# Macaron block with retention: x transposed by the load, and attention within a chunk by halves

**Trace summary.** The page is one execution under the profiler, slowest core; times in us unless marked ns, Lnnn a source line. Parts: engine busy times, 40 slices in busy tenths (PEclk is TensorE's granted clock), DMA queues, the critical chain, the costliest instruction groups (busy, mean ns, idle before and its releaser), DMA issues.

```text
span 41.6 us, 1217 instructions; the slowest of 8 cores (40.4 to 41.6 us)
## 1 busy us (share of the span) xinstructions
PE 36.7 (88%) x433; PEld 28.1 (68%) x433; DVE 26.6 (64%) x86; ACT 20.2 (49%) x56; POOL 19.1 (46%) x40
## 2 busy tenths in 40 slices
PE   1999999999999999999799999999999897976400
PEld 1241798778899544689588989898989674853200
DVE  0000606128998899889969999492747499877600
ACT  0009444532760079999999430647262656171300
POOL 4820050985199999999369200005050634034000
PEclk9999999999999999999999999999999999999995
DMA  0279689989500000000000000000000000003021
GB/s 0 12 172 321 77 240 263 278 252 329 217 16 0 0 0 0 0 0 16 0 8 8 0 0 16 0 0 0 16 0 0 0 0 0 8 10 116 0 82 44
DMA packets 2310, 2.60 MB, mean 62 GB/s; under 512 B 384, under 2 KB 1792, under 8 KB 2304
## 3 DMA queue, kind: packets, MB, share of 16 engines
q1 hardware_dynamic: 1584, 1.72, 16.8%
q10 hardware_dynamic: 720, 0.80, 6.8%
HBM read 2.26 MB, written 0.26 MB: 61 GB/s over the span
## 4 chain that ended last, share of the span: by engine, by line
PE 84%; DVE 4%; issue 3%; ACT 2%; DVEq 0%
PE bank L835 10%; PE bank L700 10%; PE bank L790 8%; PE bank L841 6%; PE bank L855 6%; PE bank L782 5%; PE bank L737 5%; PE bank L745 5%; PE bank L753 4%; PE bank L762 3%; PE bank L796 3%; PE bank L866 2%; PE bank L822 2%; ACT y_t L376 2%; PE bank L705 2%
## 5 line engine op out<-in xcount | busy, mean ns | idle before, releaser
L257 POOL TENSOR_TENSOR sgr<-sg,rstd 128x256 f32<-128x256 f32 x3 | 1.8, 616 | 7.9 <-DVE rstd L567 7.9
L547 DVE TENSOR_TENSOR probs<-bank,causal 128x512 f32<-128x512 f32 x8 | 5.0, 682 | 0.4 <-PE bank L782 0.4
L700 PE MATMUL bank<-const-bfloat16-1.0 128*128 128x512 bf16 x10 | 4.2, 576 | 0.8 <-PEq L1015 0.8
L835 PE MATMUL bank<-v_o,probs 128*64 128x33 f32 x128 | 4.5, 224 | 0.0
L835 PEld LDWEIGHTS bank<-v_o,probs 128*64 128x64 f32 x128 | 4.1, 138 | 0.3 <-issue 0.2
L790 PE MATMUL bank<-wvg,x1t_o 128*128 128x512 f32 x8 | 3.6, 592 | 0.0
L264 POOL TENSOR_TENSOR xb<-x,mu_b 128x128 f32<-128x128 f32 x4 | 1.8, 454 | 3.8 <-DVE x L589 3.8
L855 PE MATMUL bank<-wo_t,y_t 128*128 128x128 f32 x16 | 2.7, 288 | 0.6 <-ACT y_t L376 0.6
L198 POOL TENSOR_TENSOR xm_o<-x_o,bn_o 128x256 f32<-128x256 f32 x2 | 1.2, 615 | 4.3 <-DVE bn_o L457 4.3
L449 DVE TENSOR_SCALAR neg_im<-front_im_t 128x128 f32<-128x128 f32 x1 | 0.2, 227 | 4.3 <-DMA front_im_t<-front_im 4.3
L347 ACT ACTIVATE v_o<-bank,iv_o 128x256 f32<-128x256 f32 x4 | 1.7, 471 | 2.7 <-PE bank L790 2.7
(11 more groups left out here) (132 smaller groups left out, 95.0 us busy)
## 6 DMA issues: line engine op xcount, KB each, us to landing
tab_p<-keys_pre SPq DMA_DIRECT2D x1, 512.0 KB, 8.9
x_p<-x_pre SPq DMA_DIRECT2D x1, 256.0 KB, 6.4
wvg<-w_vg SPq DMA_DIRECT2D x1, 256.0 KB, 7.7
cos_sin<-turns ACTq DMA_DIRECT2D x1, 256.0 KB, 9.1
out<-res SPq DMA_DIRECT2D x4, 64.0 KB, 1.6
wqk<-w_qk ACTq DMA_DIRECT2D x1, 192.0 KB, 6.6
front_im_t<-front_im ACTq DMA_DIRECT2D x1, 128.5 KB, 3.5
front_re_t<-front_re SPq DMA_DIRECT2D x1, 128.0 KB, 3.3
```

The costliest lines, as they stand in the source:

```text
L257: tt(sgr[:, t, :, :], sg[:, t, :, :], rstd[:, t, :].rearrange("p (h o) -> p h o", o=1).to_broadcast([128, HEADS, VAL]), ALU.mult).then_inc ...
L547: tt(probs[:, pair, r, :, :, :], ps_sc[pair][r].rearrange("p (t f i) -> p t f i", t=2, f=2), causal[:].rearrange("p (o u i) -> p o u i", o ...
L700: mm(ps[:], bright[:, 0:128], bright, start=True, stop=True)
L835: mm(ps_o[t][i:i + QUERIES, h * VA:(h + 1) * VA], probs[:, pair, r, n, f, i:i + QUERIES], v_o[:, t, h, :], start=(h == 0), stop=True, skip ...
```

**Starting point.**

- time, median of 3: 43.17 us (42.95 to 43.27)
- profiled execution: 43.3 us, span of its slowest core 41.6 us
- busy share of the span: PE 88%, VectorE 64%, ScalarE 49%, GpSimd 46%
- chain of waits: PE 84%, VectorE 4%, ScalarE 2%
- busy from 12 to 20 us: PE 8.0 us, VectorE 7.3, GpSimd 7.7, ScalarE 5.3
- granted clock of TensorE: 1.00 up to 36 us, 0.89 behind it
- loads: 2.1 MB, done by about 12 us
- steps on one chunk's o: squares 0.39 us, head sums 0.42, weights 0.17, root 0.21, inverse 0.20, gate scaled (GpSimd) 0.62, gated (VectorE) 0.42

**Reference program.**

```python
x = L0_attn_x                                    # (4, 1024, 128)
x = x + 0.5 * ffn(layernorm(x))                  # ffn: fft, w_freq, real of ifft, + bias
x = x + attn(layernorm(x))
x = x + 0.5 * ffn(layernorm(x))

def attn(x):                                     # 8 heads, key 16, value 32
    q, k, v, g = x @ wq, x @ wk * KEY_DIM ** (-0.5), x @ wv, x @ wg
    qr = q * cos + _rotate_every_two(q) * sin
    kr = k * cos + _rotate_every_two(k) * sin
    qk = jnp.einsum('bhik,bhjk->bhij', qr, kr) * mask[None]   # causal, decays with i - j
    qk = qk / jnp.clip(jnp.abs(qk.sum(-1, keepdims=True)), 1.0, None)
    out = jnp.einsum('bhij,bhjd->bihd', qk, vr)
    out = out * jax.lax.rsqrt(jnp.mean(out * out, axis=-1, keepdims=True) + EPS)
    return (jax.nn.silu(g) * out.reshape(b, s, VALUE_DIM)) @ wo
```

**Patch.**

- x of the own tokens and of the tokens before comes a second time by DMA, already transposed on the host; TensorE's transposes and ScalarE's copies of x are gone, and two of the ten idle products.
- A chunk's scores are computed by halves of its tokens: early keys against all queries (the part for late queries goes to columns of its own, which need no mask) and late keys against late queries. The quarter of early queries and late keys, all zeros under the mask, is not computed. In every second chunk the halves lie in swapped partitions, so the host orders the tokens so and orders the output back.
- VectorE masks two heads' banks in one operation, the two diagonal quarters alone; ScalarE copies the unmasked quarter.
- The weighing is one 64x64 product for each diagonal quarter, and one for the quarter off the diagonal, which stands behind the state's product.
- The gate is multiplied onto o first (VectorE), and the normalisation's factor second (GpSimd), for all four chunks.
- The order of work on all engines, and the PSUM banks, are laid out anew. In code that is cut here, ScalarE's order is changed alike and GpSimd makes the causal mask in five operations.

```diff
-CHUNK = 128
+CHUNK, HALF = 128, 64
...
-        probs = sb("probs", [128, 2, QUAD, 2, 2, CHUNK])
+        diag, off = sb("diagonal", [128, 2, 2, 2, 2, 2, HALF]), sb("off_diagonal", [128, 2, 2, 2, 2, HALF])
...
+        rows_early, rows_late = [slice(0, HALF), slice(HALF, CHUNK)], [slice(HALF, CHUNK), slice(0, HALF)]
+        sc_bank = [[4, 5, 0, 1], [2, 3, 6, 7]]
+        slot = [[int(sc_bank[p][r] > sc_bank[p][r ^ 1]) for r in range(QUAD)] for p in range(2)]
+
+        def diag_col(n, f):
+            return 2 * CHUNK * n + f * HALF
+
+        def two_banks(pair, j):
+
+            lo, hi = sorted(sc_bank[pair][2 * j:2 * j + 2])
+            return psum[:].rearrange("p (s n c) -> p s n c", s=8, n=2)[:, lo:hi + 1:hi - lo, :, :]
...
+            sp.dma_start(xt_o[:], x_own_t).then_inc(s_xto, 16)
...
-            def gate_scaled(t):
-                pool.wait_ge(s_sg, t + 1)
+            def gated_scaled(t):
+                pool.wait_ge(s_og, t + 1)
                 pool.wait_ge(s_rstd, t + 1)
-                tt(sgr[:, t, :, :], sg[:, t, :, :],
+                tt(heads(y[:, t, :]), og[:, t, :, :],
                    rstd[:, t, :].rearrange("p (h o) -> p h o", o=1).to_broadcast([128, HEADS, VAL]),
-                   ALU.mult).then_inc(s_sgr, 1)
+                   ALU.mult).then_inc(s_y, 1)
...
             constants_set()
             centered(x_o, xm_o, bn_o, 0, s_xo0, s_bn1o, s_xmo)
+            biased(xm_o, xhb_o, 0, s_xmo, s_xhbo)
             centered(x_o, xm_o, bn_o, 1, s_xo1, s_bn1o, s_xmo)
-            biased(xm_o, xhb_o, 0, s_xmo, s_xhbo)
             biased(xm_o, xhb_o, 1, s_xmo, s_xhbo)
-            means_biased(0)
             centered(x_p, xm_p, bn_p, 0, s_xp, s_bn1p, s_xmp)
+            centered(x_p, xm_p, bn_p, 1, s_xp, s_bn1p, s_xmp)
             biased(xm_p, xhb_p, 0, s_xmp, s_xhbp)
-            centered(x_p, xm_p, bn_p, 1, s_xp, s_bn1p, s_xmp)
             biased(xm_p, xhb_p, 1, s_xmp, s_xhbp)
             key_tables()
+            second_roots()
             normalized(0)
             normalized(1)
-            second_roots()
             floor_scaled()
+            ones_of_values()
+            means_biased(0)
             means_biased(1)
-            ones_of_values()
             keys_before(0)
             keys_summed()
-            gate_scaled(0)
-            gate_scaled(1)
-            gate_scaled(2)
+            gated_scaled(0)
+            gated_scaled(1)
+            gated_scaled(2)
+            gated_scaled(3)
             third_biased(0)
...
+            act.dma_start(xt_p[:], x_pre_t).then_inc(s_xtp, 16)
...
+            def off_diagonal(pair, j):
+                act.wait_ge(s_pr[pair], j + 1)
+                copy(off[:, pair, j, :, :, :].rearrange("p s f i -> p s (f i)"), two_banks(pair, j)[:, :, 0, CHUNK:2 * CHUNK]
+                     ).then_inc(s_of[pair], 1)
...
-            def masked(pair, r):
-                dve.wait_ge(s_sc[pair], r + 1)
-                dve.wait_ge(s_causal, 1)
-                tt(probs[:, pair, r, :, :, :], ps_sc[pair][r].rearrange("p (t f i) -> p t f i", t=2, f=2),
-                   causal[:].rearrange("p (o u i) -> p o u i", o=1, u=1).to_broadcast([128, 2, 2, CHUNK]), ALU.mult
-                   ).then_inc(s_pr[pair], 1)
+            def masked(pair, j):
+                dve.wait_ge(s_sc[pair], 2 * j + 2)
+                dve.wait_ge(s_causal, 4)
+                tt(diag[:, pair, j, :, :, :, :].rearrange("p s n f i -> p s n (f i)"),
+                   two_banks(pair, j)[:, :, :, 0:CHUNK],
+                   causal[:].rearrange("p (s n f) i -> p s n (f i)", s=1, n=1).to_broadcast([128, 2, 2, CHUNK]),
+                   ALU.mult).then_inc(s_pr[pair], 1)
...
             def gated(t):
-                dve.wait_ge(s_sgr, t + 1)
                 dve.wait_ge(s_osq, t + 1)
-                tt(heads(y[:, t, :]), heads(ps_o[t][:, OUT])[:, :, 0:VAL], sgr[:, t, :, :], ALU.mult).then_inc(s_y, 1)
-
-            def last_gated():
-                dve.wait_ge(s_osq, OWN)
-                dve.wait_ge(s_sg, OWN)
-                tt(sgr[:, OWN - 1, :, :], heads(ps_o[OWN - 1][:, OUT])[:, :, 0:VAL], sg[:, OWN - 1, :, :], ALU.mult
-                   ).then_inc(s_og, 1)
-
-            def last_scaled():
-                dve.wait_ge(s_rstd, OWN)
-                dve.wait_ge(s_og, 1)
-                tt(heads(y[:, OWN - 1, :]), sgr[:, OWN - 1, :, :],
-                   rstd[:, OWN - 1, :].rearrange("p (h o) -> p h o", o=1).to_broadcast([128, HEADS, VAL]), ALU.mult
-                   ).then_inc(s_y, 1)
+                dve.wait_ge(s_sg, t + 1)
+                tt(og[:, t, :, :], heads(ps_o[t][:, OUT])[:, :, 0:VAL], sg[:, t, :, :], ALU.mult).then_inc(s_og, 1)
...
             turned_queries(1)
+            first_means(0)
+            first_means(1)
             key_before_cos(0)
+            key_before_cos(1)
             key_before_sin(0)
             key_before_sin(1)
-            key_before_cos(1)
+            masked(0, 0)
             keys_before(1)
-            masked(0, 0)
             masked(0, 1)
-            masked(0, 2)
-            masked(0, 3)
             masked(1, 0)
             masked(1, 1)
-            masked(1, 2)
+            gated(0)
             head_sums(0)
             floored(0)
             head_weights(0)
-            masked(1, 3)
+            floored(1)
+            head_sums(1)
+            head_weights(1)
             head_inverse(0)
-            head_sums(1)
-            floored(1)
-            gated(0)
-            head_weights(1)
-            head_inverse(1)
             head_sums(2)
             floored(2)
+            head_inverse(1)
             head_weights(2)
             gated(1)
             head_inverse(2)
-            second_residual(0)
+            gated(2)
             head_sums(3)
             floored(3)
             head_weights(3)
-            gated(2)
+            gated(3)
             head_inverse(3)
+            second_residual(0)
             second_residual(1)
             third_stats_pair()
...
-                pe.wait_ge(s_xt, pair + 1)
+                pe.wait_ge(s_xt, 16)
...
-                    cols = slice((2 * pair + n) * CHUNK, (2 * pair + n + 1) * CHUNK)
+                    first = (2 * pair + n) * CHUNK
+                    early, late = first + n * HALF, first + HALF - n * HALF
                     for f in range(2):
                         for r in range(4):
-                            rows = slice(32 * r, 32 * r + 32)
-                            last = mm(ps_sc[pair][r][:, (2 * n + f) * CHUNK:(2 * n + f + 1) * CHUNK],
-                                      k_t[rows, f, cols], qcs[rows, f, cols], start=True, stop=True)
+                            rows, bank = slice(32 * r, 32 * r + 32), ps_sc[pair][r]
+                            both = bank[rows_early[n], n * CHUNK + f * HALF:n * CHUNK + f * HALF + 2 * CHUNK].rearrange(
+                                "p (two c) -> p two c", two=2)[:, :, 0:HALF]
+                            mm(both, k_t[rows, f, early:early + HALF], qcs[rows, f, first:first + CHUNK], start=True,
+                               stop=True)
+                            last = mm(bank[rows_late[n], diag_col(n, f):diag_col(n, f) + HALF],
+                                      k_t[rows, f, late:late + HALF], qcs[rows, f, late:late + HALF],
+                                      start=True, stop=True)
                             if n == 1 and f == 1:
...
-                pe.wait_ge(s_pr[pair], 4)
+                early, late = rows_early[n], rows_late[n]
+                pe.wait_ge(s_pr[pair], 2)
                 pe.wait_ge(s_v, t + 1)
                 pe.wait_ge(s_vones, 1)
                 for h in range(HEADS):
                     f, r = divmod(h, QUAD)
-                    for i in range(0, CHUNK, QUERIES):
-                        mm(ps_o[t][i:i + QUERIES, h * VA:(h + 1) * VA], probs[:, pair, r, n, f, i:i + QUERIES],
-                           v_o[:, t, h, :], start=(h == 0), stop=True, skip_group_check=True)
+                    j, s, cols = r // 2, slot[pair][r], slice(h * VA, (h + 1) * VA)
+                    mm(ps_o[t][early, cols], diag[early, pair, j, s, n, f, :], v_o[early, t, h, :], start=(h == 0),
+                       stop=True, skip_group_check=True)
+                    last = mm(ps_o[t][late, cols], diag[late, pair, j, s, n, f, :], v_o[late, t, h, :], start=(h == 0),
+                              stop=True, skip_group_check=True)
+                last.then_inc(s_weighed, 1)
 
             def across(t):
+                pair, n = divmod(t, 2)
+                early, late = rows_early[n], rows_late[n]
                 pe.wait_ge(s_st, t + 1)
                 for f in range(2):
-                    last = mm(ps_o[t][:, f * HALF_W:(f + 1) * HALF_W], qcs[:, f, t * CHUNK:(t + 1) * CHUNK],
+                    mm(ps_o[t][:, f * HALF_W:(f + 1) * HALF_W], qcs[:, f, t * CHUNK:(t + 1) * CHUNK],
```

(204 more changed lines are left out.)

38 lines of the change are left out of this document (17 added, 21 removed).

**Predicted.** TensorE was taken to bound the kernel, with the chain of waits on it for 84% of the span. Sum: 43.17 - 0.7 (front) + 0.2 (middle) - 0.9 (tail) = 41.8 us, between 40.7 and 43.7.

**After the run.** New time over old: 1.212, so slower.

The changed kernel took 52.10 us (51.85 to 52.35 over four runs) against 43.22 us: a ratio of 1.212, with a 95% interval of 1.205 to 1.219. The forecast was 41.8 us. Times here are medians of all runs, while a ratio leaves out those in which the cores of a whole die were slower at a lower clock (two of these four).

A forecast was written before the change was run, and what follows sets the result against it.

The forecast's parts named there:

- The price of a quarter product: Weighing in the middle: at 0.035 us an issue, diagonal products cost about half of 1.12 us, the 16 off-diagonal issues about 0.55.
- 0.2 us lost in the middle: Scores and weighing of the chunks: smaller products gain nothing in weighing, scores may lose 0.1 us a pair; 0.2 us lost.
- The rival that it named: Off-diagonal weighing: no overlap in one position, 0.07 us an issue, 4.5 us added, about 46 us; slower overall given 0.17.
- 0.7 us gained in front: Before the first weighing: some 1.5 us of transposes and idle products leave TensorE, VectorE and GpSimd hold part back; 0.7 gained.
- 0.9 us gained in the tail: From last product of o to last transposition of y: 3.8 us before, some 0.9 of handing over; 0.9 gained.
- Masks mostly off the path: VectorE's masks, eight of 0.68 us to four: only the first near the path, TensorE busy otherwise through most of 4.28 us.

**Why the prediction was wrong.**

**The main cause.** The change added 32 products (64 issues) of a quarter of the array off the diagonal, in one and the same position (one 64x64 quarter of the array) for a chunk, at 0.065 us an issue; an fp32 product is two issues. That makes four stretches of 1.05 us on the critical path, 4.2 us. And with them TensorE's clock falls to 1.2 GHz between 31 and 35 us on five of eight cores, with TensorE busy by the records: 5.3 us more on the slowest (50.5 us against 45.2 on a core that kept its clock). With these products left out no core fell there, cores without a fall elsewhere ended at 40.9 to 41.8 us, and the kernel took 46.45 us; with 12 full-array products put among them the clock held there on all cores. A second fall, in front, lies behind this one: core 4, the only one with it, ended at 48.0 us.

**The price of a quarter product.** The prediction put the 16 issues off the diagonal of a chunk at about 0.55 us, and the 32 diagonal ones at half of the old 1.12. This step failed, and with it the forecast. It took the 0.035 us per issue of the old weighing as the price of an issue. But there two column halves of the array took turns, each at 0.066 us; the price belongs to the position. Diagonal quarters still stand in two positions, and 32 of them still took 1.06 us. Products off the diagonal stand in one, and 16 took 1.05 us. With the products off the diagonal put in turn with diagonal ones of other chunks, 48 issues in three positions took 1.07 us. By the Trainium skill, "TensorEngine Tiling (Array Packing)", section "Key Properties", different tiles work independently and can load weights and multiply in parallel; the 48 issues in the time of 16 agree. The prediction counted 0.2 us lost in the middle; it was 4.3 (last product of o at 36.65 us, not 32.33). The rival that it named, one position without overlap, had 0.07 us per issue and 4.5 us, and was nearly right: 0.065 and 4.2.

**The clock.** The prediction had no step for it, and put it at nothing in the sum and in the rival: 46 us by the rival, 52.1 measured. The granted clock before was at full speed to 36 us on every core, and fell only in the tail. Now it was at half speed on five cores for 7 to 14 us from the middle on, and on one in front. The falls in front came on cores where TensorE had waited 1.2 to 2.2 us for a load, and with the wait filled there was none in four runs; other cores waited up to 2.0 us and kept their clock. The Trainium skill, "TensorE: Matmul & The Clock Gate", describes half rate as the default that activity lifts (section "What's actually happening") and warns of idle gaps between bursts of products (section "Why this matters for your kernels"). The falls in front agree with that in kind. In the middle there was no gap by the records: TensorE showed 4.00 us busy from 28 to 32 us and again from 32 to 36 us, while its clock went from 1.00 to 0.54.

**0.7 us gained in front.** The prediction counted them for the transposes taken off TensorE, with the new loads landing before they are wanted. This step failed too: on the core at full clock the first weighing began at 24.40 us, on the slowest before at 24.43. The transposes and copies are gone, but TensorE now idles 0.80 us for own x and 1.16 us for the earlier tokens' x, both loaded later than they were wanted, and 0.70 us ahead of the scores, where the chain shows no releaser. On one to three cores of a run the clock falls behind the wait as well, from about 8 to 15 us, which costs some 3 us: with whole chunks again and the rest of the change kept the kernel took 46.9 us, and with idle products filling the waits, on another chip, 44.5 us.

**0.9 us gained in the tail.** Nearly right: from the last product of o to the last transposition of y, where the prediction saw the gain, it was 3.04 us (36.65 to 39.69) in place of 3.81; to the end, 8.55 in place of 9.27, 0.7 us less. The clock has no part in it: on the slowest core before it fell only from 40 us on, when TensorE had no product left.

**Masks mostly off the path.** The prediction counted nothing for halving VectorE's masks, as TensorE had other work through most of them. That held for the old order only: in the changed kernel, with four masks, TensorE waits for none of them on core 0, but with the eight masks and whole chunks back in the new order it waited 0.8 us for one on every core.

**What stays open.** Why some cores keep their clock through the same stretch and others do not was not shown; nor how much of the long fall is due to the one position and how much to the small products as such. Why the same wait in front brings one core down and not another is open too, and so is what the new order of work costs: with whole chunks back and both waits filled the kernel was still 1.1 us slower than before.

**To carry to other kernels.**

Price a small product by its position in the array, not by the mean gap between issues in a trace: halving a product gains nothing while the same number of positions take turns, and a series in one position pays the whole pace (here 0.065 us an issue). Put such a series in turn with products of another position: here that took 2.1 us off the chain. And a kernel on eight cores is as slow as its unluckiest one, so look at the clock of all cores: replacing TensorE's work by a load that lands late, or full products by thin ones, can cost more through the clock than it saves.

**What the runs showed of the hardware.**

- A granted clock fell to half with TensorE busy by the records: 4.00 of 4.00 us from 28 to 32 us at 1.00, and 4.00 of 4.00 us from 32 to 36 us at 0.54. With twelve full-array products put in, 3.4 us of the chain, it stayed at 1.00 from 16 to 46 us on all eight cores of the profiled run.
- The same program on eight cores falls on some and not on others: spans of 45.2 and 50.5 us in one execution.
- In front the clock fell behind waits of 1.2 to 2.2 us, on one to three cores of a profiled run, for 3 to 7 us; other cores kept it after waits of up to 2.0 us. With idle products in the wait it didn't fall in any of four runs.
- 64x64 products with 33 columns in fp32: 0.065 us an issue in one position, 0.033 with two in turn, 0.022 with three.
